# Last projection and attention over three lanes, with the directions summed on VectorE

### What does this kernel compute?

```python
y = y1 + y2 + y3 + y4                        # each direction with its Ds * u
y = (y - mean(y)) * rsqrt(var(y) + 1e-5) * ln_w + ln_b   # over 192 channels
x = x + (y * silu(z)) @ out_proj_w.T         # "post"
n = layernorm(x)                             # "attn": 96 channels
k, v = n @ Wkv;  M = mask * sum_over_positions(v.T @ k)
x = x + n @ (Wq @ M @ Wff) + bff
h = relu(q(layernorm(x)) @ q(W1) + b1)       # q: round to float8
x = x + q(h) @ q(W2) + b2
```

### Which lines change?

The last window (`overlapped` False) gets three lanes: block `c` uses lane `c % 3`. Lane 0 has banks 6 and 7 and slices of `sd`; lanes 1 and 2 have banks 1 to 4 and the scans' buffers `hs`, `pr`, `dec` and `crep`. A block waits for the block three before it where it waited for the one before. The tick distances there become 13, 4 and 6. The sum of the directions moves from ten products on TensorE and a ScalarE copy out of PSUM to five VectorE instructions on nine load buffers. The normalised activations of attention stay in `dtr` and are not stored to `t_d` and loaded again. The work beside the scans keeps its program. The core of the diff:

```diff
+class Lane:
+    def __init__(self, bank, sums, rest, attn):
+        half = "p (h t) -> p h t"
+        self.bank = bank
+        self.yk = [sums[0:CH, 2 * B * r:2 * B * (r + 1)].rearrange(half, h=2) for r in range(RK)]
+        self.zq = rest[0:CH, 0:1024].rearrange(half, h=2)
+        self.ys = rest[0:CH, 1024:2048].rearrange(half, h=2)
...
+LANES = 3
+POST_LANES, A1_LANES, FF_LANES = 13, 4, 6
...
+        lanes = [Lane(SB, sd[:, 0:3072], sd[:, 3072:5632], sd),
+                 Lane(SLOT, flat(hs), flat(pr), flat(pr)),
+                 Lane(SLOT + 2, flat(dec), flat(crep), flat(crep))]
+        tnt = [dtr[0:CH + 1, c // 2, B * (c % 2):B * (c % 2 + 1)] for c in range(C8)]
...
+        def lane(c, overlapped):
+            return lanes[0 if overlapped else c % LANES]
+
+        def through(m, c, overlapped):
+            return m - min(c, 0 if overlapped else LANES - 1)
...
 SyncE, post:
+                if not overlapped:
+                    sp.wait_ge(scan_v, W * NT)
+                    sp.wait_ge(red_p, W * NP)
+                for n in range(RK if overlapped else RK * LANES):
+                    post_load(j, n, overlapped)
...
+                        if not overlapped and s == 12:
+                            for n in range(5 * c + RK * LANES, min(5 * (c + 1) + RK * LANES, 5 * C8)):
+                                post_load(j, n, False)
 SyncE, attn:
-                        if tick - A1_EVERY * c == 6:
+                        if overlapped and tick - a1_every(overlapped) * c == 6:
                             sp.wait_ge(at_v, M + c + 1)
                             sp.dma_start(t_d[b, l][:, B * c:B * (c + 1)], tnl[c % 2][0:CH, :]).then_inc(t_out[c % 2], 16)
...
 TensorE, post:
-                        if s in SUM_AT:
+                        if overlapped and s in SUM_AT:
...
                         if s == 15:
-                            pe.wait_ge(ys_a, m + 1)
+                            if overlapped:
+                                pe.wait_ge(ys_a, m + 1)
+                            else:
+                                pe.wait_ge(yt_v, c + 1)
+                                after(pe, px_v, through(m, c, overlapped))
...
 ScalarE, post:
-                        if s == 12:
+                        if overlapped and s == 12:
                             act.wait_ge(sm_p, 5 * m + 5)
...
 VectorE, post:
+                        if not overlapped and s == 11:
+                            buf = []
+                            for n in range(5):
+                                b, arrived, count = sum_buffer(5 * m + n, 5 * C8 * N, overlapped)
+                                dve.wait_ge(arrived, count)
+                                buf.append(b)
+                            dve.tensor_tensor(buf[0], buf[0], buf[1], ALU.add).then_inc(ya_v, 1)
+                            dve.tensor_tensor(buf[2], buf[2], buf[3], ALU.add).then_inc(ya_v, 1)
+                            dve.wait_ge(ya_v, 3 * c + 2)
+                            for h in range(2):
+                                ins = dve.scalar_tensor_tensor(buf[4][:, h, :], buf[4][:, h, :], dsum[:, order[j][1], h:h + 1],
+                                                               buf[2][:, h, :], ALU.mult, ALU.add)
+                            ins.then_inc(ya_v, 1)
+                            dve.wait_ge(ya_v, 3 * c + 3)
+                            after(dve, pj_p, through(m, c, overlapped))
+                            dve.tensor_tensor(v.ys, buf[0], buf[4], ALU.add).then_inc(yt_v, 1)
                         if s == 24:
```

More of the change, by code:

```diff
@@ L79, in windows @@
     return out
+class Lane:
[5 more added lines that the diff above has]
+        self.ys = rest[0:CH, 1024:2048].rearrange(half, h=2)
+        self.xch = rest[0:CH, 2048:2560]
+        self.xa = attn[0:CH, 0:B]
+        self.sq = attn[0:CH, B:2 * B]
+        self.kvs = attn[:, 1024:1792].rearrange("p (t n) -> p t n", n=D)
+        self.xq = attn[0:CH, 3072:3200].bitcast(F8)
+        self.h16 = attn[:, 3200:3968].bitcast(F16).rearrange("p (m t) -> p m t", m=HT)
+        self.hq = attn[:, 1792:2176].bitcast(F8).rearrange("p (m t) -> p m t", m=HT)
+        self.y16 = attn[0:CH, 2176:2432].bitcast(F16)
 class Job:
@@ L280, in build_program, with flat @@
         nbias = sb("nbias", [CH, 1])
[L282 to L285, removed]
+        def flat(v):
+            return v[:, :, :].rearrange("p r t -> p (r t)")
+        lanes = [Lane(SB, sd[:, 0:3072], sd[:, 3072:5632], sd),
+                 Lane(SLOT, flat(hs), flat(pr), flat(pr)),
+                 Lane(SLOT + 2, flat(dec), flat(crep), flat(crep))]
+        lanes[0].hq = sd[:, 3968:4352].bitcast(F8).rearrange("p (m t) -> p m t", m=HT)
+        lanes[0].y16 = sd[0:CH, 4352:4608].bitcast(F16)
         cst = sd[0:CH, 0:2048].rearrange("p (v h t) -> p v h t", v=2, h=2)
-        xa = sd[0:CH, 0:B]
-        sq = sd[0:CH, B:2 * B]
-        kvs = sd[:, 1024:1792].rearrange("p (t n) -> p t n", n=D)
         tnl = [sd[0:CH + 1, 2048 + B * r:2048 + B * (r + 1)] for r in range(2)]
[L291 to L294, removed]
+        tnt = [dtr[0:CH + 1, c // 2, B * (c % 2):B * (c % 2 + 1)] for c in range(C8)]
         macc = sd[0:CH, 4608:4704]
@@ L362, in build_program @@
         yk_in = [sem(f"yk_in{r}") for r in range(RK)]
+        ya_v, yt_v = sem("ya_v"), sem("yt_v")
+        ykt_in = [sem(f"ykt_in{r}") for r in range(RK * LANES)]
         xch_in, zq_in = sem("xch_in"), sem("zq_in")
+        xcht_in, zqt_in = [sem(f"xcht_in{r}") for r in range(LANES)], [sem(f"zqt_in{r}") for r in range(LANES)]
         sm_p, ys_a, ct_p, xc_a = sem("sm_p"), sem("ys_a"), sem("ct_p"), sem("xc_a")
@@ L401, in unit_tick, with post_every, a1_every, ff_every @@
             return (c * MM + UEND[v]) // conv_rate(overlapped)
-        POST_TICKS = POST_EVERY * (C8 - 1) + 39
+        def post_every(overlapped):
+            return POST_EVERY if overlapped else POST_LANES
+        def a1_every(overlapped):
+            return A1_EVERY if overlapped else A1_LANES
+        def ff_every(overlapped):
+            return FF_EVERY if overlapped else FF_LANES
+        def post_ticks(overlapped):
+            return post_every(overlapped) * (C8 - 1) + 39
+        def a1_ticks(overlapped):
+            return a1_every(overlapped) * (C8 - 1) + 12
+        def ff_ticks(overlapped):
+            return ff_every(overlapped) * (C8 - 1) + 18
+        def landed(m, c, one, of_lane, size, overlapped):
+            return (one, size * (m + 1)) if overlapped else (of_lane[c % LANES], size * (c // LANES + 1))
         def x_lead(job, overlapped):
             return X_LEAD if job.loaded and overlapped else 0
-        A1_TICKS = A1_EVERY * (C8 - 1) + 12
         A2_TICKS = C8 + 4
-        FF_TICKS = FF_EVERY * (C8 - 1) + 18
         block = ctx.enter_context(nc.Block())
@@ L473, in pre, with post_load @@
                     yield
-            def post_load(j, c, i):
+            def post_load(j, n, overlapped):
                 l = order[j][1]
-                e = 5 * (C8 * before["post", j].post + c) + i
-                after(sp, sm_p, e - RK + 1)
+                c, i = divmod(n, 5)
+                e0 = 5 * C8 * before["post", j].post
+                e = e0 + n
+                if overlapped:
+                    after(sp, sm_p, e - RK + 1)
+                else:
+                    after(sp, yt_v, (n - RK * LANES) // 5 + 1)
+                buf, arrived, _ = sum_buffer(e, e0, overlapped)
                 for h in range(2):
@@ L496, in post @@
                 after(sp, fy_a, C8 * done.attn)
-                for i in range(RK):
-                    post_load(j, 0, i)
+                if not overlapped:
[3 more added lines that the diff above has]
+                    post_load(j, n, overlapped)
                 x = a["x"][b] if l == 0 else x_d[b]
-                for tick in range(POST_TICKS):
+                for tick in range(post_ticks(overlapped)):
@@ L509, in post @@
[L509 to L512, removed]
+                            arrived, _ = landed(m, c, xch_in, xcht_in, 16, overlapped)
+                            sp.dma_start(lane(c, overlapped).xch, x[:, B * c:B * (c + 1)]).then_inc(arrived, 16)
+                        if overlapped and s in (3, 5):
+                            post_load(j, 5 * c + RK + (s - 3) // 2, True)
@@ L529, in attn @@
                     yield
-                for tick in range(A1_TICKS):
+                for tick in range(a1_ticks(overlapped)):
                     for c in range(C8):
-                        if tick - A1_EVERY * c == 6:
+                        if overlapped and tick - a1_every(overlapped) * c == 6:
                             sp.wait_ge(at_v, M + c + 1)
@@ L537, in attn @@
                     yield
-                for r in range(2):
-                    sp.wait_ge(t_out[r], 16 * (N + 1) * C8 // 2)
+                if overlapped:
+                    for r in range(2):
+                        sp.wait_ge(t_out[r], 16 * (N + 1) * C8 // 2)
```

(122 more changed lines are left out.)

105 lines of the change are left out of this document (60 added, 45 removed).

### What did one profiled run look like?

How to read it: one execution, slowest core, us unless ns; L and a number is a source line. 1 busy time by engine, 2 the same in 40 slices (tenths; PEclk the granted TensorE clock), 3 DMA queues, 4 the chain that set the end, 5 groups by cost and what they waited for, 6 DMA issues and landing times.

```text
span 12667.6 us, 94576 instructions
## 1 busy us (share of the span) xinstructions
PE 9137.1 (72%) x26432; PEld 2291.2 (18%) x26432; DVE 10108.9 (80%) x5979; ACT 7125.6 (56%) x10802; POOL 9745.3 (77%) x4231
## 2 busy tenths in 40 slices
PE   6866677866778677777767777786777767777665
PEld 2211111211112111211111211121112211122121
DVE  2899987898888988888888887888888888888500
ACT  3655545655556555665556655567456665576424
POOL 1888887888788988888887887887878888888500
PEclk8955576865778567777777877787677867777665
DMA  3666588576765566556665678665775546555310
GB/s 81 144 126 127 126 148 144 127 139 126 151 134 142 121 153 148 136 125 149 146 155 115 139 142 138 136 141 121 143 147 129 144 117 156 141 133 121 96 45 15
DMA packets 1782986, 1636.70 MB, mean 129 GB/s; under 512 B 1323311, under 2 KB 1324625, under 8 KB 1782461
## 3 DMA queue, kind: packets, MB, share of 16 engines
q1 hardware_dynamic: 1782460, 1630.65, 59.1%
HBM read 627.40 MB, written 197.66 MB: 65 GB/s over the span
## 4 chain that ended last, share of the span: by engine, by line
PE 27%; issue 20%; DVE 17%; POOL 16%; ACT 10%; SPq 5%; DMA 4%; DVEq 0%; POOLq 0%; ACTq 0%
POOL pr L1410 10%; DVE hs L1338 8%; DVE ps L1323 7%; PE ps L876 4%; PE ps L694 4%; PE ps L721 4%; PE ps L863 3%; POOL dur L1418 3%; PE ps L854 3%; POOL us L1401 2%; SPq L600 2%; ACT dec L1114 2%; PE ps L838 2%; ACT ps L1114 1%; DVE hs L1334 1%
## 5 line engine op out<-in xcount | busy, mean ns | idle before, releaser
L1410 POOL TENSOR_TENSOR pr<-hs,crep 128x1024 f32<-128x1024 f32 x3072 | 7192.5, 2354 | 1753.2 <-DVE hs L1338 1118.3
L1338 DVE TENSOR_TENSOR_SCAN hs<-dec,carry,ps 128x1024 f32<-128x1024 f32 x1728 | 4053.8, 2346 | 227.9 <-POOL pr L1410 7.7
L1323 DVE TENSOR_TENSOR ps<-ps,dur 128x1024 f32<-128x1024 f32 x2304 | 2791.2, 1211 | 969.6 <-PE ps L863 765.4
L863 PE MATMUL ps<-sbc,selb 96*128 96x512 bf16 x4608 | 1874.6, 503 | 1752.3 <-DVE hs L1338 1187.8
L1114 ACT ACTIVATE dec<-dtr,ac 128x1024 f32<-128x1024 f32 x2304 | 2613.3, 1136 | 423.0 <-DVE hs L1338 415.1
L876 PE MATMUL ps<-pr,red 128*32 128x512 f32 x12288 | 2340.6, 845 | 114.2 <-POOL pr L1410 111.8
L1418 POOL TENSOR_TENSOR dur<-dur,brep 128x1024 f32<-128x1024 f32 x768 | 1808.1, 2354 | 171.9 <-DMA brep<-bc_d 98.4
L1121 ACT ACTIVATE carry<-hs 128x1 f32<-128x1 f32 x2304 | 459.1, 199 | 2543.9 <-DVE hs L1338 2231.1
L1334 DVE TENSOR_TENSOR_SCAN hs<-ps,carry,dur 128x1024 f32<-128x1024 f32 x576 | 1339.4, 2335 | 331.2 <-POOL dur L1418 230.0
L1338 DVE TENSOR_TENSOR_SCAN hs<-dec,zero,ps 128x1024 f32<-128x1024 f32 x576 | 1351.1, 2346 | 72.5 <-DVE ps L1323 2.0
L694 PE MATMUL ps<-xb,tapw 96*96 96x512 f32 x2304 | 1206.1, 638 | 43.4 <-ACT sd L953 40.9
(11 more groups left out here) (117 smaller groups left out, 7088.8 us busy)
## 6 DMA issues: line engine op xcount, KB each, us to landing
dtr<-de SPq DMA_DIRECT2D x768, 512.0 KB, 7.9
dur<-us SPq DMA_DIRECT2D x768, 512.0 KB, 8.5
crep<-bc_d SPq DMA_DIRECT2D x512, 512.0 KB, 6.0
ust<-u_d SPq DMA_DIRECT2D x256, 384.0 KB, 6.1
y_d<-yst SPq DMA_DIRECT2D x768, 128.0 KB, 4.3
sd<-y_d SPq DMA_DIRECT2D x512, 192.0 KB, 4.8
brep<-bc_d SPq DMA_DIRECT2D x128, 512.0 KB, 7.3
u_d<-sd SPq DMA_DIRECT2D x64, 384.0 KB, 3.2
```

Source lines behind the costliest of these rows:

```text
L863: mm = pe.matmul(ps[:, SLOT + 2 * (n % RS) + hf, :], selb[:, i % GT // 2, :], sbc[:, w % 2, B * hf:B * (hf + 1)], start=True, stop=True)
L1323: dve.tensor_tensor(slot(n), slot(n), dur[:, 2 * (G % 2) + i % 2, :], ALU.mult).then_inc(bu_v, 1)
L1338: dve.tensor_tensor_scan(hs[:, n % RH, :], dec[:, others(n) % RD, :], slot(n), init, ALU.mult, ALU.add).then_inc(scan_v, 1)
L1410: pool.tensor_tensor(pr[:, n % RP, :], hs[:, n % RH, :], crep[:, q, :], ALU.mult).then_inc(prod_g, 1)
```

### What were the times without the change?

| | before |
|---|---|
| median of the timed runs, us | 12685.33 |
| the profiled execution's own time, us | 12669.79 |
| span of its trace, us | 12667.6 |
| last scan work to the end (post 7, attentions 6 and 7), us of the span | 11926 to 12668 |
| mean granted TensorE clock, whole span (1 is full speed) | 0.717 |
| granted clock, 12000 to 12100 / 12200 to 12300 / 12300 to 12400 us | 0.72 / 0.50 / 0.50 |
| TensorE matmul busy in the same three stretches | 68% / 70% / 50% |
| TensorE matmuls of one block of attention's first pass, us busy | 8.5 |
| ScalarE in one block of the feed-forward, us busy | 8.8 |
| one block of post: centring products 3.7 us; two ScalarE copies of 96x1024 after them 2.0; Ln and Exp 1.2; VectorE scaling 1.3 | |

### Faster or slower?

The changed kernel takes 12445.74 us (median of four runs, 12441.39 to 12458.54) against 12684.88 us for the kernel before (four runs, 12682.57 to 12688.81). The quotient of these two medians is 0.9811. The profiled execution took 12449.82 us with a span of 12448.0 us.

The account below looks back on a forecast made before the run. Behind the scans no engine is full; blocks wait through their own chain and for banks. Post gives 60 us, two attentions with feed-forwards 90, together 150 at half clock, plus 15 counted for full clock: 12520 us, range 12465 to 12570.

Parts of the forecast that it names:

- What bounds the kernel there: Behind the scans, last 742 us: no engine full; TensorE, ScalarE, VectorE step in turn inside a block; next block waits for banks.
- Post, 60 us less: Post behind the scans: about 24 us a block instead of 32.7, so from 265 to about 205 us.
- Two terms of the forecast's sum: Post, per block: centring about 7 us at half clock, and VectorE's direction sums about 5 us.
- Moving the sums off TensorE: Post: 12 us of direction sums leave TensorE and become four VectorE passes, at most 1.2 us each, about 5 us.
- Attention's two passes, 29 us less each, and 15 us more for the clock: Each attention: first pass 25 us less, second 4 less; 15 us counted in all for a possible full clock.
- TensorE's 8.5 us a block: Attention's first pass falls from 12.1 us a block to TensorE's own 8.5 us, 25 us less each time.
- up to 40 more: Attention's first pass: if, being denser, it draws the full clock, up to 40 us more come; 15 counted.
- Feed-forward, 16 us less each: Feed-forward: nears ScalarE's 8.8 busy us plus some 3 of handovers, about 12 instead of 14.9 us a block.
- The sum: Whole kernel: 150 us less at half clock plus 15 counted for full clock, giving 12520 us, range 12465 to 12570.
- The other side: VectorE's in-order program stretches post to 38 us a block, attention gains nothing, near 12730 us; slower by over 0.2%: 0.03.

### Why was the prediction right in kind and too small?

The main cause of the measured outcome is the order in which the blocks are issued behind the scans, with the clock that it brings along. The work behind the scans shrank from 744.0 to 512.3 us, that is by 231.7. With the old tick distances put back and everything else of the change kept, it took 689.8 us (and the kernel 12634.57): the order carries 177.5 us of the gain. Most of that is attention's two passes, 110.1 and 109.1 us in the old order and 55.9 and 55.6 in the new. The new order without the lanes was not run, so how much of this gain needs the lanes as well is not shown.

- *What bounds the kernel there.* The forecast said that no engine is full behind the scans, that a block waits through its own chain, and that the next block waits for its banks. The chain is right: with the old tick distances put back alone, attention's first pass was again at the 12.06 us a block of the kernel before. The banks are not what held it: that run had all three lanes. The forecast gave the credit to lanes and order together; there the lanes alone change nothing.
- *Post, 60 us less.* Right, 60.5, and for the reason given: VectorE's in-order program makes a circle through neighbouring blocks, forecast at 24 us and measured at 23.85. With nothing but VectorE's sum issued ahead of the scaling of the block before, post fell on to 119.8 us, which shows that the sum stood in the circle. Two terms of the forecast's sum missed and nearly cancelled, which was luck. Centring took 5.9 us, not 7: the granted clock was 0.50 in its first 3 us and 0.85 in its last 2.3. The sums took 6.9, not 5, since GpSimd held up one instruction in them by 2.0 us.
- *Moving the sums off TensorE.* The forecast took it as a relief. With the sums put back on TensorE, inside the lanes, post took 184.1 us instead of 207.2. In the old order the move may have paid: a block of post went from 32.7 to 27.45 us with the sums on VectorE, but the other parts of the change were in that run too. In the new order it cost 2.9 to 3.1 us a block. It put five more instructions into the engine that closes the circle, and with it the granted clock of post was 0.64 instead of 0.90; how the cost divides between the two was not run.
- *Attention's two passes, 29 us less each, and 15 us more for the clock.* This is the term that was mis-sized. The forecast took TensorE's 8.5 us a block as the floor at half clock and priced the full clock as a chance, "up to 40 more". The pass got the full clock after its first 13 us and went to 4.2 us a block; the two passes together fell by 61.8 and 61.1 us, against 29 each. At twice the clock the 8.5 us had to be halved over sixteen blocks, some 68 us; even the "up to" was too small, and counting 15 of it assumed that the clock would mostly stay at half. No run had the new order at half clock over a whole pass, so the 8.5 us themselves are not tested. The second pass of attention 6 gave 6.8 us (18.3 to 11.5), not 4. With the old order in this pass and small filling products that held the clock at 1.00, a block took 8.27 us: from 12.06, the clock alone gives 3.8 us, and the new order on top of it 4.1. In the changed kernel they came as a pair: the same products ran at 0.50 in the old order and at 1.00 in the new.
- *Feed-forward, 16 us less each.* Measured 24.2 and 24.1. The forecast let ScalarE's busy time and 3 us of handovers set the pace, about 12 us a block. After the first, blocks started 10.6 to 11.7 us apart, and one of 10.8 us in the chain holds 5.7 us of ScalarE and 4.7 of TensorE: the pace is set by both in turn, with ScalarE busy for 67 of 96 us. The rest of the miss is filling and draining, priced too high.
- *The sum.* Forecast 165 us off and 12520 us, at least 12465; the median of 12445.74 lies 19 us below that range. By the ratio on record, 0.9827, the 12684.88 us become 12465.4, its edge. Behind the scans 231.7 us went where 165 were forecast. What the two attentions gave beyond their terms is most of that miss (61.8 + 61.1 - 58 - 15 = 50 us), the two feed-forwards are 16.
- *The other side.* It was that VectorE's long program would stretch post to 38 us a block. VectorE did become the engine that sets post, at 23.85 us, well below the 32.7 of before.

### What carries over to other kernels?

More banks and buffers may give nothing by themselves where each engine runs its program in order: with three lanes and the old order attention's first pass kept its 12.06 us a block. When blocks overlap, write down the circle that the engines' orders close and look for the instruction that needn't stand in it; here one sum issued eight ticks earlier was worth 87 us of post, with the higher clock that came along. And price TensorE's work twice, at half and at full clock: here the denser order ran at full clock and the old one at half, and moving the sums off TensorE left the stage with a lower clock for what stayed on it.

### What did the runs show of the hardware that was not expected?

In post of the changed kernel VectorE and GpSimd held each other up where both read operands that lie in SBUF. In the timeline of the changed kernel (start us, length us, engine, line, what):

```profile
12015.99 1.21 DVE L1350 TENSOR_TENSOR dec<-dec,sd 96x1024 f32<-96x1024 f32 x1
12016.57 2.84 POOL L1492 TENSOR_TENSOR crep<-crep 96x1024 f32<-96x1024 f32 x1 [20.89 <-ACT crep L1079]
12017.24 3.37 DVE L1353 SCALAR_TENSOR_TENSOR sd<-sd,dsum,dec 96x512 f32<-96x512 f32 x2
```

GpSimd's product begins while VectorE's add runs and takes 2.84 us, where it took 2.34 before the change. VectorE's next pair takes 3.37 us and ends after GpSimd has done. With the old tick distances, where the two do not meet in post, GpSimd's product takes 2.34 us and the same pair 1.41, in all eight blocks:

```profile
12040.92 1.41 DVE L1353 SCALAR_TENSOR_TENSOR sd<-sd,dsum,dec 96x512 f32<-96x512 f32 x2
```

In the changed kernel the pair takes 3.37 us in the seven blocks in which they meet and 1.41 in the first, in which they don't. Of the 2.60 us of "issue" in the chain, 2.0 are this wait and the rest is the pair's own work. The Trainium skill, "SBUF — State Buffer", section "Who interferes with whom", says that a VectorE instruction with two SBUF inputs and a GpSimd instruction that reads SBUF exclude each other for a whole instruction; the trace agrees, with 0.5 us lost on one side and 2.0 on the other. With the sum issued ahead five blocks had a wait of this size, three on an add (3.32 to 3.36 us instead of 1.2) and two on the pair (3.38); none of the five stood on the chain there. That the wait is the port was not tried by a run of its own.
